# Moving layers, interactions and copies within a fused embedding tower, and two of four small transfers to ScalarE's queue

**Profile.** One profiled execution on the slowest core, in us unless ns is written; L12 is line 12 of the kernel. 1 busy time (PEld: TensorE's weight loads), 2 busy tenths in 40 slices (PEclk: granted clock), 3 DMA queues, 4 the chain that ended last, 5 costly groups with the idle time before them and its releaser, 6 DMA issues.

```text
span 126.7 us, 4257 instructions
## 1 busy us (share of the span) xinstructions
PE 109.1 (86%) x1850; PEld 95.5 (75%) x1850; DVE 70.6 (56%) x172; ACT 55.0 (43%) x145; POOL 72.1 (57%) x75
## 2 busy tenths in 40 slices
PE   4999999999999899993999949796938997359993
PEld 4767777878879799892899929685928995359991
DVE  6089999999978960456078331335901147644021
ACT  4194309539349514188039711234910237544021
POOL 3879787888887978787777777787860000000000
PEclk9999999999999999999779999999996899755699
DMA  2994859385441394121312122121211000000000
GB/s 49 300 234 114 276 137 270 85 234 172 142 112 46 80 409 160 45 70 43 78 47 62 51 68 62 41 66 48 62 51 27 0 5 5 9 7 5 0 0 0
DMA packets 4929, 11.64 MB, mean 92 GB/s; under 512 B 2128, under 2 KB 2308, under 8 KB 4784
## 3 DMA queue, kind: packets, MB, share of 16 engines
q1 hardware_dynamic: 2736, 6.92, 18.0%
q0 software_dynamic: 2176, 4.46, 13.5%
HBM read 11.24 MB, written 0.00 MB: 89 GB/s over the span
## 4 chain that ended last, share of the span: by engine, by line
PE 69%; DVE 10%; ACT 7%; issue 5%; DMA 4%; SPq 3%; POOL 0%; POOLq 0%; DVEq 0%
PE acc L378 20%; PE acc L483 11%; PE acc L419 10%; PE wide L461 8%; DVE pairs L258 4%; ACT pairs L258 4%; DMA pairs<-stage 4%; PE acc L523 4%; SPq L325 3%; PE wide L370 3%; PE tp L432 3%; PE wide L474 3%; PE acc L538 2%; PE acc L512 2%; DVE low L648 2%
## 5 line engine op out<-in xcount | busy, mean ns | idle before, releaser
L358 POOL DMA_INDIRECT rows<-in_tbl_dram,idx x68 | 71.3, 1049 | 21.6 <-issue 20.1
L638 DVE TENSOR_SCALAR onehot<-wanted,rownum 125x1024 fp32r<-125x1024 f32 x40 | 27.2, 744 | 4.8 <-ACT wanted L751 4.8
L258 DVE COPY pairs<-wide 26x64 f32<-26x64 f32 (+2 forms) x80 | 16.3, 203 | 21.3 <-PE wide L461 16.7
L483 PE MATMUL acc<-pairs,w_sb 128*128 128x128 f32 x128 | 17.9, 308 | 4.8 <-DMA pairs<-stage 4.8
L483 PEld LDWEIGHTS acc<-pairs,w_sb 128*128 128x128 f32 x128 | 17.4, 222 | 5.4 <-DMA pairs<-stage 5.3
L258 ACT COPY pairs<-wide 26x64 f32<-26x64 f32 (+2 forms) x80 | 15.5, 194 | 10.3 <-PE wide L461 5.4
L378 PE MATMUL acc<-onehot,high 125*128 125x512 f32 x48 | 19.3, 438 | 0.0
L419 PE MATMUL acc<-onehot,high 125*128 125x256 f32 x64 | 17.9, 313 | 0.5 <-DVE low L648 0.5
L378 PE MATMUL acc<-onehot,low 125*128 125x512 f32 x48 | 18.0, 408 | 0.0
L419 PE MATMUL acc<-onehot,low 125*128 125x256 f32 x64 | 16.6, 292 | 0.0
L745 ACT CAST high<-table 125x1024 fp32r<-125x1024 f32 x10 | 10.5, 1050 | 14.0 <-PE acc L378 10.0
(11 more groups left out here) (39 smaller groups left out, 102.7 us busy)
## 6 DMA issues: line engine op xcount, KB each, us to landing
table<-in_tbl_dram SPq DMA_DIRECT2D x10, 448.0 KB
rows<-in_tbl_dram,idx POOLq DMA_INDIRECT x68, 2.7
w_sb<-in_w_dram SPq DMA_DIRECT2D x1, 1024.0 KB, 4.7
table<-in_tbl_dram SPq DMA_DIRECT2D x10, 52.0 KB
w_sb<-in_w_dram SPq DMA_DIRECT2D x1, 512.0 KB, 6.2
pairs<-in_dense_dram SPq DMA_DIRECT2D x4, 8.0 KB
pairs<-stage SPq DMA_DIRECT2D x4, 4.5 KB
pairs<-stage SPq DMA_DIRECT2D x4, 9.0 KB
```

The lines of the kernel that those rows point to most:

```text
L258: last = copy(pairs[QUAD * j:QUAD * j + rows_of.shape[0], c, tiles, b0:b0 + REGION], rows_of[:, :, j:j + QUADS * (tiles.stop - tiles.start ...
L358: pool.indirect_dma_start(rows[:, c % ROWBUFS, t, :], None, gathered[t], bass.IndirectOffsetOnAxis(ap=idx[:, c, t:t + 1].bitcast(U32), axi ...
L483: last = nc.tensor.matmul(h1_bank(o), w1_sb[:, r, o * P:(o + 1) * P], pairs[:, c, r, :], start=(r == 0), stop=(r == TILES - 1))
L638: nc.vector.tensor_scalar(onehot[:, n % HOTBUFS, 0:WIDTH[p], :], wanted[:, p % 2, 0:WIDTH[p], :], rownum[:, k:k + 1], None, ALU.is_equal). ...
```

**Old kernel.**

| | us |
|---|---|
| time, median of 3 (lowest to highest) | 128.77 (128.05 to 129.44) |
| the profiled execution's own time | 128.86 |
| its span in the trace | 126.7 |
| PE, DVE, ACT, POOL busy | 109.1, 70.6, 55.0, 72.1 |
| `gram(1, 0, 0)` starts | 60.00 |
| layer 1 of chunk 0, 1, 2 starts | 67.33, 76.26, 95.50 |
| `gram(2, 1, 0)` ends, `gram(2, 1, 1)` ends | 86.12, 88.79 |
| last gather issued, issue to landing | 93.56, 2.5 |
| first `late_gram` starts | 109.67 |
| layer 1 of chunk 3, its first and last matmul | 117.4, 122.2 |

**Computes.**

```python
def reference(dense_ctx, ids, tables, W_top1, b_top1, W_top2, b_top2, W_top3):
    e = jnp.stack([tables[f][ids[:, f]] for f in range(27)], axis=1)   # (512, 27, 128)
    inter = jnp.einsum('bnd,bmd->bnm', e, e)
    i, j = jnp.triu_indices(27, k=1)
    z = inter[:, i, j]                                                 # 351 pairs
    h = jnp.concatenate([z, dense_ctx], axis=1)                        # 351 + 16
    h = jnp.maximum(h @ W_top1 + b_top1, 0.0)
    h = jnp.maximum(h @ W_top2 + b_top2, 0.0)
    return h @ W_top3
```

**Modification.** The order of calls changes on all three compute engines. The copies of transposed groups 6, 7 and 9 go from ScalarE to VectorE and that of group 8 from VectorE to ScalarE; ScalarE copies interaction region (1, 0) ahead of the last picked half. On TensorE groups 8 and 9 are transposed earlier; `gram(2, 1, 1)` goes ahead of layer 3 of chunk 1; layer 1 of chunk 2 is split around `transposes(18)`; layers 2 and 3 of chunk 2 go later; `keep_busy(2, 8)` and `keep_busy(3, 6)` go. Of the four moves of chunks 2 and 3, numbers 1 and 3 are issued by ScalarE. The arithmetic stays.

```diff
+        def move(queue, c, j):
+            u0, u1 = PER_QUADRANT * j, min(PER_QUADRANT * (j + 1), LOW)
+            at = QUAD * j + MOVED
+            return queue.dma_start(pairs[at:at + u1, c, 0:u1 - u0, :], stage[0:u1, c % 2, u0:u1, :])
...
-                move(c)
+                for j in range(0, MOVES, 1 if c < 2 else 2):
+                    move(sp, c, j).then_inc(s_moved[c % 2], 16)
...  TensorE
+            transposes(8)
             gram(0, 1, 0)
-            transposes(8)
             pick_half(b, 1, 0, 2)
+            transposes(9)
             gram(0, 1, 1)
             pick_half(b, 1, 2, 4)
-            transposes(9)
             gram(1, 0, 0)
...
             gram(2, 1, 0)
+            gram(2, 1, 1)
             layer3(1)
-            gram(2, 1, 1)
             transposes(15)
-            keep_busy(2, 8)
             transposes(16)
             keep_busy(2, 6)
             transposes(17)
-            layer1(2, h1_order(2))
+            layer1(2, h1_order(2)[0:2])
             transposes(18)
-            layer2(2, (0, 1))
+            layer1(2, h1_order(2)[2:4])
             gram(3, 0, 0)
             gram(3, 0, 1)
-            layer2(2, (2, 3))
+            layer2(2, (0, 1))
             gram(3, 1, 0)
             gram(3, 1, 1)
             last_transposes()
-            layer3(2)
+            layer2(2, (2, 3))
             late_gram(0, 0)
             late_gram(0, 1)
+            layer3(2)
             late_gram(1, 0)
             late_gram(1, 1)
-            keep_busy(3, 6)
...  VectorE
+            transposed(6)
+            transposed(7)
             dve.wait_ge(s_cleared, 1)
             dve.wait_ge(s_small, 48)
             gram_out(0, 0)
-            transposed(8)
+            transposed(9)
             gram_out(0, 1)
...
-            h1_blocks(2, h1_order(2))
+            h1_blocks(2, h1_order(2)[0:2])
             transposed(18)
+            h1_blocks(2, h1_order(2)[2:4])
             early_part(0)
-            h2_block(2)
             early_part(1)
             dve.wait_ge(s_tp, END + 1)
             end_out(nc.vector.tensor_copy, 0).then_inc(s_embend[0], 1)
-            y_row(2)
+            h2_block(2)
             for h in range(REGIONS):
                 dve.wait_ge(s_lategram, h + 1)
                 late_out(nc.vector.tensor_copy, LASTC, h, (0, 1)).then_inc(s_late[0], 1)
+                if h == 0:
+                    y_row(2)
...  ScalarE, early_part(h) of chunk 3
+                if h == REGIONS - 1:
+                    for e in range(2):
+                        act.wait_ge(s_stage[e], 1)
+                    for j in range(1, MOVES, 2):
+                        move(act, LASTC, j).then_inc(s_moved[LASTC % 2], 16)
                 early_out(nc.scalar.copy, h, (2, 3)).then_inc(s_pairs[1], 1)
...  ScalarE
-            transposed(6)
             act.wait_ge(s_cleared, 1)
             act.wait_ge(s_small, 48)
-            transposed(7)
             half_out(WHOLE, 1)
+            transposed(8)
             gram_out(0, 0)
             gram_out(0, 1)
-            transposed(9)
+            gram_out(1, 0)
             half_out(WHOLE + 1, 1)
-            gram_out(1, 0)
             gram_out(1, 1)
...
             gram_out(2, 1)
+            for e in range(2):
+                act.wait_ge(s_pairs[e], REGIONS * 3)
+            for j in range(1, MOVES, 2):
+                move(act, 2, j).then_inc(s_moved[0], 16)
             transposed(15)
             transposed(17)
             h1_blocks(2, h1_order(2))
             early_part(0)
-            h2_block(2)
             early_part(1)
             act.wait_ge(s_tp, END + 2)
             end_out(nc.scalar.copy, 1).then_inc(s_embend[1], 1)
+            h2_block(2)
```

More of the change, by code:

```diff
@@ L318, in _ @@
             sp.dma_start(w2_sb[:, :, :], w2).then_inc(s_w2, 16)
[L320 to L326, removed]
             def store_y(c):
```

**Estimate beforehand.** From 57 us on, a loop of TensorE, copies of its products and moves sets the end, ScalarE slow in chunk 1. 6 + 1.5 + 1.4 - 0.4 - 1 = 7.5, called 8.3 with shrinking gaps: 120.5 us, range 117.0 to 124.5.

**After the run.** The kernel now needs 3.2% less time.

The changed kernel takes 125.22 us (median of 4, 123.93 to 126.02) against 129.06 (4 runs) before: a ratio of 0.968, 95% interval 0.958 to 0.979. That is faster by 3.8 us, less than half of the 8.3 forecast and outside the range. Its span in the trace is 124.1 us.

A forecast was written before the change was run, and what follows sets the result against it.

The forecast's parts named there:

- the end of chunk 1's copies: ScalarE's last copy of chunk 1 near 66.2 us instead of 70.95, so that chunk's layer 1 starts about 4.5 us earlier.
- The third chunk's layer 1 opens 6 us earlier: Layer 1 of chunk 2 would open near 88 us instead of 95.5; 6 us of the 7.4 counted.
- Interactions ahead of layer 3: In chunk 2, gram(2, 1, 1) no longer waits for layer 3: about 1.4 us saved.
- Two queues for four moves: Chunk 2: two queues of two moves replace four at 0.75 us each, saving 1.5 us before layer 1 opens.
- The gather that was to cap this step at 6 us: Group 18's gather, landing only near 91 us, limits the earlier opening of chunk 2's layer 1 to 6 us.
- With chunk 3's interactions ahead of layer 2, the late interactions come another 1.5 us forward: Running chunk 3's interactions before layer 2 was to bring late_gram forward by another 1.5 us.
- The late interactions cost what they did, plus 0.4 for layer 3: Layer 3 of chunk 2, placed between the late interactions, was to cost 0.4 us.
- Filler ahead of the last layers: 1.4 us saved: Removing keep_busy(3, 6) drops 2.86 us at half clock; 1.4 us counted since the clock rises no sooner.
- A low clock in layer 1 of chunk 2, half of 2 us lost: Less filler before chunk 2's layer 1 lowers its clock, costing up to 2 us; half counted, part hiding under the gather.
- Up to 2 us more from shrinking idle gaps, of which 0.8 was counted: Beyond the summed 7.5 us, up to 2 us more where idle gaps shrink; the forecast said 8.3.
- The strongest way to slower, a clock at half level from 85 us to the end: Without filler, half clock from 85 us costs TensorE about 12 us more: 132 us; slower by over 1% given 0.04.

**Why the prediction was wrong: two new waits took back what the late part gained.**

**The main cause of the measured gain is the early part.** Copying transposed group 9 on VectorE and chunk 1's first region ahead of the last picked half on ScalarE took away TensorE's 2.12 us wait and brought layer 1 of chunk 1 forward by 3.2 us (76.26 to 73.04). Made alone, this part gave 124.12 us against 130.56 on one chip, a ratio of 0.952, with layer 1 of chunk 1 at 71.91. Which of its two halves gives more was not tried apart. The direction and the mechanism were forecast; the size was put at 4.5 us, and two traces of the whole change give 3.2 and 3.4. The term that was mis-sized is the end of chunk 1's copies, forecast for 66.2 instead of 70.95: the second region's interactions ran until 65.9, so its copies ended at 68.5, 2.5 us earlier and not 4.75. The remaining 0.7 of the 3.2 stands in no step of the forecast and was not isolated: the same four moves took 0.7 us less from their first issue to layer 1.

**Everything behind that nets nothing.** From layer 1 of chunk 1 to the end the kernel before took 50.4 us, the changed one 51.1 and 50.5 in two traces, and the one with the early part alone 50.2; the forecast wanted about 4 us less. Step by step:

- *The third chunk's layer 1 opens 6 us earlier.* It started 4.9 us earlier (95.50 to 90.57). Interactions ahead of layer 3 gave 1.0 us where 1.4 was forecast. Two queues for four moves gave 0.7 us from first issue to layer 1, where 1.5 was forecast: ScalarE's first move took 1.54 us to issue, where SyncE's take 0.73, so the last issue began 1.57 us behind the first, where it was 2.30 with SyncE alone. TensorE meanwhile idled 3.35 us for a copy that stood behind the moves in ScalarE's list. The gather that was to cap this step at 6 us did not: the transposes of its group started at 94.04 without a wait. The Trainium skill, DMA: Bandwidth & Descriptors, "Issuing engines are not separate DMA queues", says that issuing from several engines saves only the time that it takes to initiate the transfers; the trace agrees, with 0.7 us saved, and adds the price of it to the engine that issues.
- *With chunk 3's interactions ahead of layer 2, the late interactions come another 1.5 us forward.* This step failed. They came 1.3 us later, measured from layer 1 of chunk 2 (14.17 to 15.50 us). The forecast charged ScalarE's issuing to one copy of chunk 2 and overlooked chunk 3, where the two issues of 0.69 and 0.74 us stand between its stage copies and its copy of the last transposed half, for which TensorE waited 3.12 us. With those two moves given back to SyncE, the late interactions started 3.03 us behind the ones before them instead of 4.60, and the time was 124.17 us, on a chip where the kernel before took 130.56.
- *The late interactions cost what they did, plus 0.4 for layer 3.* This step failed most: they took 7.89 us for 5.03. TensorE ran out of instructions for 2.40 us in the middle and 1.24 near the end, against one gap of 1.49 before, and the sum had no term for this. In each of four traces (the changed kernel twice, with chunk 3's moves on SyncE, with all moves on SyncE) the gap is 2.40 us and ends 3.50 us after the first late interaction, whenever that starts: 106.07 to 109.57, 105.31 to 108.81, 103.31 to 106.81, 102.16 to 105.66. In each of them one packet on the instruction queue starts 1.10 to 1.36 us after the first late interaction, and TensorE goes on 2.1 to 2.4 us after the packet started.
- *What sets the gap is how many instructions stand ahead of the wait.* Between two gaps of the changed kernel lie 18 + 4 + 8 + 95 = 125 matmul records, each with its weight load. When TensorE stopped to wait for the last copies, it was 30 records behind the last gap; in the kernel before it was 50 (42 + 4 + 4), and the next block was there in time. With ten matmuls of four columns added ahead (20 records, 2.29 us in idle time) it was 50 again, the packet started 3.8 us before the late interactions, the gap vanished, and the time fell to a ratio of 0.929 (121.77 us). Of the 20 records that had gone from this place, 16 are the removed filler of chunk 2, `keep_busy(2, 8)`, and 4 are layer 3 of chunk 2, moved behind the wait. The Trainium skill, Runtime: NRT & Kernel Launch, "Instruction fetch mechanics", says that instructions come in blocks of 256 and that fetching the next is mostly hidden; the trace agrees with the block (125 matmul records with their weight loads are 250, and waits come on top) and not with "hidden", at up to 2.40 us a time.
- *Filler ahead of the last layers: 1.4 us saved.* Correct in mechanism: from the end of the late interactions to the end of the span 12.0 us became 10.15. It saves 1.85, as 2.86 us of filler at half clock go and layer 1 of chunk 3 has more of its work at the half level (5.73 us for 4.83).
- *A low clock in layer 1 of chunk 2, half of 2 us lost.* It was low, but no more than before: the first half took 3.63 us at a clock of 0.58 and the second 1.95, together 5.58 us for 5.46. The term was worth 0.1 us and not 1.
- *Up to 2 us more from shrinking idle gaps, of which 0.8 was counted.* This had no row behind it, and TensorE's idle time grew, from 17.6 us (126.7 less 109.1 busy) to 19.5 (124.1 less 104.6).
- *The strongest way to slower, a clock at half level from 85 us to the end.* It didn't come: the mean granted clock from 85 us to the end was 0.83 before and 0.83 after.

With both waits taken away (the ten narrow matmuls, and chunk 3's moves on SyncE) the time is 119.65 us, a ratio of 0.917, and the part behind layer 1 of chunk 1 takes 45.3 us. Some 1.6 us of that is a layer 1 of chunk 2 at full clock, which these edits were not shown to bring. Without it the part takes 46.9, 3.5 less than before, near the 4 that were forecast: the gains of the late part were there, and the change gave them back in ScalarE's queue and in TensorE's instruction stream.

That the gap is a fetch of instructions rests on its place, its constant length, its move by exactly the 20 records added, and the instruction packet that falls into it and, with those records, ahead of it. Which instruction sets the fetch off was not isolated, only that 30 records ahead of the wait are too few and 50 enough. That ScalarE's first issue is slow because it is its first was not tried apart; in chunk 3 both took some 0.7 us.

**What to carry to other kernels.**

Where a trace has "issue" gaps within a run of many small matmuls, look whether a packet of the instruction queue falls into them, count the instructions between them, and keep that count in mind in every reordering: removing harmless filler, or moving work across a wait, shifts the places where the engine runs dry, and a few cheap instructions in an idle stretch ahead can shift them back. A transfer that is moved to a compute engine's queue costs that engine its issue time at that place in its list, so look at what stands right behind it. Try the parts of a reordering apart: one of them may carry all of the gain.

**What the runs showed that was not expected.**

- Twenty matmul records added in idle time shortened the rest of the kernel by 2.0 to 2.6 us.
- A gap of 2.40 us in four traces, each time ending 3.50 us after the wait ahead of it was over, with next to nothing on the compute engines meanwhile and one instruction packet moving.
- The first move on ScalarE's queue took 1.54 us to issue, the next three 0.69 to 0.74; in four further traces the first took 1.54 or 1.55.
